# More unread TensorE products in the planned gaps of a fused audio tower's third part, and ahead of three of its parts

### Which function is being tuned?

```python
h = relu(windows_of_5(x) @ W + b)                  # 16 x 371 x 128
h = h + attention_8_heads(layernorm(h))            # full, head size 64
h = h + top1_of_8_experts(layernorm(h))            # each row through one expert, 128 -> 512 -> 128, exact gelu
h = h + sliding_window_attention(layernorm(h))     # 8 heads of 16, 65 keys around each query
h = h + mixed_experts(layernorm(h))                # causal attention, 2 heads of 64, l2-normed q and k -> y;
                                                   # then all 8 experts on y, 128 -> 512 -> 128, weighted by softmax(y @ gate_W + gate_b)
return h
```

### What does the change do?

The third part's `keep_busy` gives a planned gap one product for each 0.22 us beyond the first 0.2 us, with no upper limit; before it was one for each 0.45 us and at most eight. Further unread products of the same kind stand at the start of TensorE's stream in three parts: 60 ahead of the routed tiles, 30 ahead of the third part, 16 ahead of the dense experts. The first part has a `keep_busy` of its own, which stays as it was.

```diff
@@ second part, TensorE
             def _(pe):
                 mm, tr = nc.tensor.matmul, nc.tensor.transpose
+
+                for _ in range(60):
+                    mm(bank[:, 7, 0:NQ * QT], identb[:], flat(mask["c_band_k"][:]), start=True, stop=True)
                 pe.wait_ge(s["tables_ready"], 1)
@@ third part, TensorE
                 def keep_busy(z):
 
-                    for _ in range(min(int(z.idle / .45), 8)):
+                    for _ in range(int(max(z.idle - .2, 0) / .22)):
                         mm(bank[:, 6, 0:NQ * QT], identb[:], flat(mask["c_band_k"][:]), start=True, stop=True)
@@
+                for _ in range(30):
+                    mm(bank[:, 6, 0:NQ * QT], identb[:], flat(mask["c_band_k"][:]), start=True, stop=True)
                 stages = {"norm2": norm(0), "norm3": norm(1), ...}
                 in_order("PE", stages, runs, LAYER1, order, idle, keep_busy)
@@ fourth part, TensorE
+                for _ in range(16):
+                    mm(bank[:, 7, 0:NQ * QT], identb[:], flat(mask["c_band_k"][:]), start=True, stop=True)
                 LAG = 3
                 for n in range(N + LAG):
```

### Where does the old version spend its time?

One profiled execution on the slowest core, in us unless ns is written; L12 is line 12 of the kernel. 1 busy time (PEld: TensorE's weight loads), 2 busy tenths in 40 slices (PEclk: granted clock), 3 DMA queues, 4 the chain that ended last, 5 costly groups with the idle time before them and its releaser, 6 DMA issues. The chain is left out here.

```text
span 2490.6 us, 36389 instructions
## 1 busy us (share of the span) xinstructions
PE 2193.8 (88%) x13232; PEld 1364.1 (55%) x13232; DVE 1588.4 (64%) x3383; ACT 1105.3 (44%) x2321; POOL 397.9 (16%) x463
## 2 busy tenths in 40 slices
PE   5989898998898985997887888888888799999998
PEld 2545454554444543785555665566556466666665
DVE  6365556655555552455565656656665399999998
ACT  4555555554445552333243334333433255555554
POOL 0011111100001000002222122211120022222222
PEclk7998888888888887998798998999999699999999
DMA  4010000010000000111000000000000111111111
GB/s 142 7 26 17 23 23 23 23 53 20 20 20 22 18 16 20 53 56 49 10 11 16 19 27 23 17 13 11 10 16 11 54 39 62 62 62 62 62 62 37
DMA packets 62885, 82.10 MB, mean 33 GB/s; under 512 B 12454, under 2 KB 57046, under 8 KB 60278
## 3 DMA queue, kind: packets, MB, share of 16 engines
q1 hardware_dynamic: 54708, 63.40, 8.8%
q0 software_dynamic: 5168, 14.51, 1.8%
q10 hardware_dynamic: 2834, 1.88, 0.2%
HBM read 49.97 MB, written 13.83 MB: 26 GB/s over the span
## 5 line engine op out<-in xcount | busy, mean ns | idle before, releaser
L1895 ACT ACTIVATE s_arena<-bank,s_m_b 128x371 f32<-128x371 f32 x512 | 254.6, 570 | 240.5 <-PE bank L1851 238.4
L1921 DVE TENSOR_TENSOR s_arena<-s_arena 128x742 f16<-128x742 f32 x256 | 290.3, 1134 | 8.8
L792 PE MATMUL bank<-s_arena,s_V 128*128 128x371 f32 (+1 forms) x768 | 266.9, 483 | 13.7 <-ACT s_arena L918 13.6
L792 PEld LDWEIGHTS bank<-s_arena,s_V 128*128 128x128 f32 (+1 forms) x768 | 141.0, 192 | 98.3 <-issue 29.9
L994 DVE TENSOR_REDUCE s_Mx<-bank 128x2 f32<-128x742 f32 x192 | 172.0, 924 | 26.0 <-PE bank L760 24.0
L1849 PE MATMUL bank<-s_arena,s_up_hi 128*128 128x371 f16 x512 | 165.5, 323 | 6.2 <-DMA s_arena<-yT_lo_all 6.2
L1948 POOL TENSOR_TENSOR s_arena<-s_arena 128x371 f32<-128x371 f32 x112 | 116.1, 1037 | 321.7 <-DVE s_arena L1930 321.5
L1864 PE MATMUL bank<-s_arena,s_down 128*128 128x371 f16 x512 | 165.3, 323 | 1.2 <-DVE s_arena L1921 1.2
L1850 PE MATMUL bank<-s_arena,s_up_hi 128*128 128x371 f16 x512 | 165.6, 323 | 0.0
L1851 PE MATMUL bank<-s_arena,s_up_lo 128*128 128x371 f16 x512 | 165.5, 323 | 0.0
L1861 PE MATMUL bank<-s_arena,s_down 128*128 128x371 f16 x512 | 164.6, 321 | 0.3 <-DVE s_arena L1919 0.3
(11 more groups left out here) (298 smaller groups left out, 4687.2 us busy)
## 6 DMA issues: line engine op xcount, KB each, us to landing
s_arena<-gateT_all SPq DMA_DIRECT2D x16, 1484.0 KB, 6.6
s_arena<-s_arena SPq DMA_DIRECT2D x160, 96.0 KB, 2.1
s_down<-in_m_W POOLq DMA_DIRECT2D x3, 2048.0 KB, 8.0
s_arena<-sorted_x SPq DMA_DIRECT2D x54, 64.0 KB, 1.8
sorted_y<-s_arena SPq DMA_DIRECT2D x54, 64.0 KB, 1.5
s_rows_in<-in_x SPq DMA_DIRECT2D x14, 187.5 KB, 2.4
s_h0T<-s_arena SPq DMA_DIRECT2D x128, 1.5 KB
s_Wo<-in_m_W POOLq DMA_DIRECT2D x8, 256.0 KB, 3.1
```

The source lines that it names most:

```text
L792: n = mm(bank[:, z.b + 3, 0:T], z.V[0:ROWS[k], k, hd // 2, D0 * (hd % 2):D0 * (hd % 2) + 2 * D0], z.P[0:ROWS[k], hd % 2, k, :], start=k == ...
L1895: nc.scalar.activation(d.hid[:, c, :], hid_bank(n, c), ACT.Gelu_apprx_tanh, bias=res["m1_b1"][:, e, c:c + 1]).then_inc(s["gelu_done"], 1)
L1921: v.tensor_tensor(d.hid_lo[:, some, :], d.hid[:, some, :], d.hid_hi[:, some, :], ALU.subtract)\
```

### How fast was the old version?

| stretch, us from the start | what runs | TensorE busy | granted TensorE clock |
|---|---|---|---|
| 950 to 1000 | end of the first part, start of the second | 17.82 | 0.66 |
| 1050 to 1100 | routed tiles | 50.00 | 1.00 |
| 1200 to 1250 | third part | 40.64 | 0.69 |
| 1450 to 1500 | third part | 43.87 | 0.97 |
| 1700 to 1750 | third part | 42.76 | 0.97 |
| 1800 to 1850 | third part | 42.90 | 0.93 |
| 1950 to 2000 | end of the third part, start of the fourth | 38.05 | 0.66 |
| 2050 to 2100 | dense experts | 50.00 | 1.00 |

### What happened to the run time?

New time over old: 0.9964, so close to no change.

| | before | after |
|---|---|---|
| median of 20 runs each, us | 2499.50 | 2489.01 |
| lowest and highest run, us | 2485.57 to 2509.18 | 2481.59 to 2508.72 |
| span of the profiled execution, us | 2490.6 | 2483.1 |
| mean granted TensorE clock of that execution | 0.900 | 0.924 |
| unread products by the third part's rule | 370 | 812 |

The ratio is 0.9964, with a 95% interval of 0.9949 to 0.9978: 0.36% faster, about 9 us, where 26 us were forecast.

The account below looks back on a forecast made before the run. TensorE was taken as the busiest engine but not always the bound, sometimes waiting for VectorE chains. Clock won back, pushed work and the dense experts' block summed as 2499 - 40 + 15 - 1 = 2473 us, range 2440 to 2512.

Parts of the forecast that it names:

- the forecast 40: Third part, stretches where TensorE is the bound: 40 us of the 93 us lost to the 1.2 GHz level come back.
- the term for pushed work: Third part: added products push real work where a planned gap doesn't exist or the clock is at half; 15 us.
- two independent terms: Third part: 40 us of clock won back and 15 us of pushed real work, entered separately in the sum.
- The forecast's worst case: Third part: gaps largely absent, low-clock stretches stay; 72 us added, about 35 won, 2536 us; slower by over 1%: 0.18.

### Why was the prediction wrong?

The kernel became 0.36% faster (2499.50 to 2489.01 us), where 1% was forecast. The main cause, outright: the unread products keep TensorE's clock up, but in the middle of the third part what they push of the real work costs as much time as the clock gives back. The middle runs from the first sequence's gate to the fifteenth's, where two sequences share the core; it is 83% of the part. With the new rule in that middle alone the kernel took 2498.47 us, a ratio of 1.0003 (0.9986 to 1.0019) to the kernel before; with it only at the third part's start and end, 2488.57 us, a ratio of 0.9962 (0.9946 to 0.9978), as much as the whole change's 0.9964 (0.9949 to 0.9978). Start and end got 76 more products, and the very first piece another 38; the other 328 are a wash. In the profiles before and after, those 328 are 53.9 us of TensorE time, idle time in the middle shrank by 31.8 us, and the clock loss (half the time at 1.2 GHz in which TensorE was busy) by 17.6: the middle became 4.5 us longer. Over 35 runs of the kernel before and 12 with the new rule in the middle, the full-speed time lost to the clock fell by 27.7 us and the rest of the span grew by 27.8.

Point by point:

- *That the third part loses some 90 us of full-speed work to the 1.2 GHz level, and that denser products take much of it back.* Right. The clock rose from 0.89 to 0.96 in the two profiles, and the loss while TensorE was busy fell from 78.1 to 32.3 us between the first norm and the last gate. The 45.8 us given back are near the forecast 40, though part was luck: the third part's start lost 17.7 us in the profile of before and 4.4 us in another execution with the same products there. With the new rule's products there it lost 1.6 to 1.7 us in three profiles and 11.9 us in a fourth.
- *That the new rule adds 150 to 400 products at 0.18 us.* Near, with somewhat more of them at somewhat less. It added 442, and in the middle one cost 0.164 us. The 0.18 came from a row of eight in which the last one's full duration is counted. The Trainium skill's page "TensorE: Matmul & The Clock Gate" gives, in its section "Wait — 56ns, not 53.3ns?", N columns divided by 2.4 GHz and some 2.5 ns more for each product at the full clock. An estimate from that is 0.1625 us for 384 columns, and the trace agrees: from the start of a row of 46 to the transposes behind it are 7.47 us, 0.162 each.
- *That most of them go into gaps and cost nothing, and that 15 us of real work is pushed.* This is the step that failed; the term for pushed work was half of what it should be, or less. Between the third part's first transposes and its last gate, 404 products were added. By the two profiles their work is 40.7 us less idle + 45.8 less clock loss - 16.2 shorter = 70.3 us, and idle time took up 40.7 of it (117.4 to 76.7), so some 30 us pushed real work. Where the higher clock only made TensorE wait longer, both this price and the clock's gain are smaller by the same amount; their difference stands. Over all runs, an estimate from how the spans of one kernel go with its clock puts the price of the whole change that nothing hid at 34 to 38 us, against 42 to 46 us won. The planner's gaps come from guessed durations, and the trace has less: ahead of the transposes of the first attention's output it plans 2.7 us for ten sequences. With no products there, TensorE waited 0.97 us. The old rule's five or six products filled just that; the new rule put eleven there, which took 1.9 us at the full clock and 3.6 at half.
- *That the share of the clock that is won and the share that is pushed are two independent terms.* They were added up as if fewer pushed products would leave the clock alone. They are the same products. Without 114 of them, ahead of those transposes, the middle's loss rose from 29.0 to 43.8 us and the time stayed: 2487.09 us, a ratio of 0.9963 (0.9946 to 0.9980). With the new rule in the middle alone and its 328 added products cut from 384 to 48 columns, their price fell from 54 to about 6 us, the middle's loss was 56.5 us against 32.3 with whole ones and 46.6 before, and the kernel took 2503.75 us, a ratio of 1.0015 (0.9984 to 1.0046). With twice as many whole products there (1246 for 623) the middle's clock was 0.98 and the kernel took 2534.44 us in a single run: there TensorE is the bound, and time added to it is paid.
- *That once per sequence the clock falls in a stretch with gaps and comes back after some microseconds of full work.* Only partly. The third part's longest fall in the kernel before came 1 us after a wait of 1.40 us, but then the clock stayed down through 27.3 us without any gap. In the kernel with the new rule alone, without the blocks at the starts of parts, it stayed down for 23.9 us so. And a shorter fall in a steady turn came after a stretch almost without gaps (window, length, busy time of PE, PEld, DVE, ACT and POOL, clock, DMA share, GB/s; all of the kernel before but the third row, which is that of the new rule alone):

```profile
1201.00:1204.50 3.50, 2.10 (x25) 1.86 (x25) 0.96 (x1) 0.99 (x2) 1.48 (x1) 0.99 0.00 0
1204.50:1231.80 27.30, 27.30 (x155) 20.93 (x154) 7.83 (x19) 7.29 (x16) 0.00 (x0) 0.50 0.04 9
1211.50:1235.40 23.90, 23.90 (x130) 18.38 (x130) 6.47 (x23) 5.04 (x11) 0.99 (x2) 0.50 0.01 4
1780.00:1784.00 4.00, 3.69 (x47) 2.96 (x46) 2.76 (x12) 1.19 (x2) 0.89 (x1) 1.00 0.02 3
1784.00:1788.00 4.00, 4.00 (x28) 2.56 (x27) 1.61 (x5) 0.30 (x1) 1.17 (x6) 0.59 0.00 0
```

  What TensorE did just before 1784 us were mostly the attention's products of 17 columns, 16 to a tile. The same fall is in the profile after the change, at 1682.7 us. The forecast's worst case held that low-clock stretches have nothing to do with gaps and stay. Of the short ones some do stay; of the long ones the end's went in all four profiles with the new rule there, the start's in three of four, and one of the four profiles with the old rule's products there has none either. The Trainium skill's page "TensorE: Matmul & The Clock Gate" says, in its section "What's actually happening", that the default is the throttled clock and that recent activity of the engine releases it. The trace agrees only in part: more products in the gaps brought the third part from 0.89 to 0.96, but an engine that the records show busy for 27.3 of 27.3 us was granted 0.50 all along. Busy time in the records is then not enough to tell that the clock is safe.
- *That the blocks ahead of the routed tiles and the third part bring about nothing, and the one ahead of the dense experts at most 2 us.* Right in sum: without all three blocks the kernel took 2490.34 us, a ratio of 0.9963 (0.9939 to 0.9987). Ahead of the routed tiles the 60 products ended 4.0 us before the data came and the clock was at half again from 1003.5 us. Ahead of the third part 76 products in a row (the block's 30 and the rule's 46) held the first transposes back by 2.1 us. At the dense experts the part got 1.7 us shorter and the step into it 1.6 us longer.
- *How far one pair of profiles can be trusted.* The spans of the profiled pair differ by 7.5 us, but their third parts alone by 16.2; outside it the time up to the routed tiles, which no edit touches, became 3.9 us longer, the routed tiles 2.2 and the step into the third part 2.7. The first of these took 997.7 to 1002.2 us in eight profiles.

What stays open: why TensorE's clock didn't come back during the 27.3 us of full work in the kernel before, whether wider products put in among the 17-column ones would earn more than they cost, and whether the middle would gain from products sized by the gaps that the trace shows. None of these was tried.

### What carries over to other kernels?

Products that nobody reads are free only where the engine really waits; anywhere else they buy clock with the same engine's time, and in this kernel's middle at about the price that it is worth. So take the gaps from the trace and not from a planner's guesses, and measure a gap with the products taken out, since filled gaps look like none. Begin where the trace shows the clock low for long while the engine works: here 76 products at the third part's start and end (and 38 ahead of the first piece) won all there was, of which the end, where one sequence is alone, gave about 8 us in every profile; 328 in the dense middle won nothing. To see which it is, close the books of a stretch from two profiles: change of length, plus idle time that went, plus clock loss that went, is the added work. Then repeat it on more executions, since where the clock falls is partly chance.

### What did the runs show of the hardware that was not expected?

- TensorE stayed at a granted clock of 0.50 through 27.3 us in which its records show it busy all the time (155 matmuls), and through 23.9 us (130 matmuls) in another kernel whose planned gaps were filled more densely.
- The number of matmuls doesn't hold the clock here. With 328 added products of 48 columns the clock loss of the third part's middle was 56.5 us, although TensorE ran as many matmuls as with 328 of 384 columns, whose loss was 32.3 us. Over ten runs the narrow ones left the full-speed time lost to the clock where it was, 257.6 us against 256.5 for the kernel before on the same chip.
- Executions of one unchanged program can differ by more than 20 us (2481.59 to 2508.72 us for the changed kernel), and the clock goes with it: in those 20 executions the span and the full-speed time lost to the clock have a correlation of 0.97. One profile of each kernel shows the mechanism well, but a stretch's difference between two of them holds several us of chance.
